# A recommendation tower on one core: a table is picked by matrix products in other tiles, and its pieces in another order

**Trace summary.** How to read it: one execution, slowest core, us unless ns; L and a number is a source line. 1 busy time by engine, 2 the same in 40 slices (tenths; PEclk the granted TensorE clock), 3 DMA queues, 4 the chain that set the end, 5 groups by cost and what they waited for, 6 DMA issues and landing times.

```text
span 532.4 us, 17298 instructions
## 1 busy us (share of the span) xinstructions
PE 507.0 (95%) x6440; PEld 415.1 (78%) x6440; DVE 265.4 (50%) x525; ACT 120.8 (23%) x217; POOL 381.4 (72%) x408
## 2 busy tenths in 40 slices
PE   0789999999999999999999999999999999999996
PEld 0577887778878788888888888788887888888784
DVE  2787736446353454536545452544636265453523
ACT  4974312211112111111211111121112111112111
POOL 6777777777777777777777777777777777777700
PEclk9989999999999999999999999999999999999999
DMA  8896221222222223221221223212222222222200
GB/s 270 238 278 184 59 76 52 54 56 57 62 58 55 55 57 75 55 58 52 61 64 52 58 54 75 58 52 59 54 75 58 54 56 54 54 57 57 52 7 2
DMA packets 26050, 39.50 MB, mean 74 GB/s; under 512 B 8151, under 2 KB 19294, under 8 KB 25966
## 3 DMA queue, kind: packets, MB, share of 16 engines
q0 software_dynamic: 12832, 26.31, 18.8%
q1 hardware_dynamic: 11550, 10.65, 6.7%
q10 hardware_dynamic: 1584, 1.44, 1.2%
HBM read 38.36 MB, written 0.01 MB: 72 GB/s over the span
## 4 chain that ended last, share of the span: by engine, by line
PE 71%; POOL 19%; issue 7%; DMA 1%; DVE 1%; ACT 0%; POOLq 0%; DVEq 0%
POOL rows L363 19%; PE acc L699 16%; PE acc L703 16%; PE acc L700 16%; PE trans L695 8%; PE gram L768 7%; PE picks L717 1%; PE picks L718 1%; PE misc L703 1%; PE misc L699 1%; PE misc L700 1%; PE misc L807 1%; DMA rows<-table,ids_sb 1%; PE misc L785 1%; DVE prod L581 0%
## 5 line engine op out<-in xcount | busy, mean ns | idle before, releaser
L363 POOL DMA_INDIRECT rows<-table,ids_sb x401 | 380.6, 949 | 123.2 <-issue 120.1
L699 PE MATMUL acc<-w_hi,emb_hi 128*128 128x512 f32 x408 | 172.8, 424 | 0.0
L703 PE MATMUL acc<-w_hi,emb_lo 128*128 128x512 f32 x408 | 162.9, 399 | 0.0
L700 PE MATMUL acc<-w_lo,emb_hi 128*128 128x512 f32 x408 | 162.2, 398 | 0.0
L561 DVE TENSOR_TENSOR emb_lo<-trans,emb_hi 128x512 fp32r<-128x512 f32 (+2 forms) x112 | 71.8, 641 | 180.9 <-ACT emb_hi L413 180.7
L413 ACT CAST emb_hi<-trans 128x512 fp32r<-128x512 f32 (+2 forms) x112 | 61.5, 549 | 335.7 <-PE trans L695 321.3
L703 PEld LDWEIGHTS acc<-w_hi,emb_lo 128*128 128x128 f32 x408 | 77.5, 190 | 19.2
L700 PEld LDWEIGHTS acc<-w_lo,emb_hi 128*128 128x128 f32 x408 | 78.1, 191 | 13.7
L699 PEld LDWEIGHTS acc<-w_hi,emb_hi 128*128 128x128 f32 x408 | 77.9, 191 | 13.7 <-issue 0.2
L695 PE MATMUL trans<-ident,rows 128*128 128x128 f32 x401 | 66.5, 286 | 19.9 <-DMA rows<-table,ids_sb 19.8
L552 DVE COPY embT<-trans 128x512 f32<-128x512 f32 (+2 forms) x112 | 72.6, 649 | 10.1 <-PE trans L695 10.1
(11 more groups left out here) (72 smaller groups left out, 343.0 us busy)
## 6 DMA issues: line engine op xcount, KB each, us to landing
side_rows<-table SPq DMA_DIRECT2D x896, 0.5 KB
w_raw<-weights SPq DMA_DIRECT2D x16, 512.0 KB, 5.6
rows<-table,ids_sb POOLq DMA_INDIRECT x401, 2.5
pick_ids_sb<-pick_ids ACTq DMA_DIRECT2D x11, 128.0 KB, 3.6
table_raw<-picked SPq DMA_DIRECT2D x2, 512.0 KB, 6.7
ids_sb<-ids SPq DMA_DIRECT2D x1, 195.0 KB, 2.6
pick_ids_sb<-pick_ids SPq DMA_DIRECT2D x1, 128.0 KB
b_sb<-b SPq DMA_DIRECT2D x1, 128.0 KB
```

Of the source, the lines that this page charges most:

```text
L363: nc.gpsimd.indirect_dma_start(rows[:, f, :], None, tables[f], bass.IndirectOffsetOnAxis(ap=ids_sb[:, tile.t * GATHERS + f:tile.t * GATHER ...
L699: nc.tensor.matmul(into, hi, weight_hi, start=first, stop=False)
L700: nc.tensor.matmul(into, hi, weight_lo, start=False, stop=False)
L703: return nc.tensor.matmul(into, lo, weight_hi, start=False, stop=final)
```

**Timings so far.**

- median of 3 runs: 535.01 us (534.86 to 535.49)
- the profiled execution: 534.24 us
- its span: 532.4 us
- mean granted TensorE clock, of full: 0.997
- PE busy: 507.0 us (95%)
- POOL busy: 381.4 us (72%)
- DVE busy: 265.4 us (50%)
- ACT busy: 120.8 us (23%)

**Computes.**

```python
e = jnp.stack([tbl_0[ids[:, 0]], ..., tbl_26[ids[:, 26]]], axis=1)      # 2048 x 27 x 128
interactions = jnp.einsum('bfd,bgd->bfg', e, e)                         # the 351 pairs above the diagonal are kept
h = concatenate([e.reshape(B, -1), pairs, dense_ctx], axis=1)           # 3456 + 351 + 16 = 3823
h = maximum(h @ W_top1 + b_top1, 0)                                     # 512
h = maximum(h @ W_top2 + b_top2, 0)                                     # 256
y = h @ W_top3                                                          # 1
```

**Change tried.**

`SECOND` names other pairs: 1, 2, 4 and 6 instead of 2, 4, 6 and 7 (counted from 0). In these pairs feature 7 comes from picks, in the others from a gather. Pair 1 is tiles 2 and 3, pair 7 is tiles 14 and 15. The pairs' number stays four, and so do the counts of gathers, picks and matmuls. The picks of pair 1 stand in tile 1, so table 0 is split in tile 1 and no longer in tile 2. Within a pair the parts of table 1 now come first and those of table 0 behind them, so that table 0 is first needed after chunk 4; the wait for the `picks` tile moves to table 1's first part with it.

```diff
-SECOND = [2, 4, 6, 7]
+SECOND = [1, 2, 4, 6]
...
 def hots_in(tile, q):
...
-    tables = picked_in(pair)
+    tables = picked_in(pair)[::-1]
...
 # in the programs of ACT and of DVE
-                    if n == 2 and q == 3:
+                    if n == 1 and q == 3:
                         split_table(0)
...
 # in pick_rows of PE
                 if part == 0:
                     pe.wait_ge(table_lo_ready[k], 1)
-                    if pair >= 1 and k == picked_in(pair)[0]:
+                    if pair >= 1 and k == 1:

                         pe.wait_ge(pick_lo_ready, pair)
                         pe.wait_ge(pick_raw_ready, 2 * pair)
```

**Estimate beforehand.** PE, busy 507.0 of 532.4 us, loses time waiting for gathered rows. Removing stops of 2.34 us, less 0.05 at tile 15, the rest costed at nothing, gives 535.0 - 2.3 = 532.7 us, range 531.7 to 534.5.

**Outcome.** The edit hardly moved the run time (-0.48%).

The changed kernel takes 532.62 us (median of 6 runs, 532.17 to 533.03) against 534.93 (534.59 to 536.1): a ratio of 0.9952, with a 95% interval of 0.9938 to 0.9966. That is 2.3 us less, as forecast, and 1.8 to 3.3 us by the interval. Its profiled execution took 532.8 us with a span of 531.0, so the two profiled executions lie only 1.4 us apart: the one of before was 0.8 us under the median of the first runs.

A forecast was written before the change was run, and what follows sets the result against it.

The forecast's parts named there:

- The four stops: PE's waits for gathered rows in tiles 2, 3 (two) and 11: 0.89, 0.89, 0.35 and 0.21 us, all to go.
- spare: How far rows are ahead of PE: start of transposes, less start of the chunk's last gather, less 2.5 us.
- Stops before 47 us "untouched": Four PE stops in tile 0 and at the door of tile 1, 18.0 us, said to stay unchanged.
- Chunk 4 of tile 15: Smallest late spare, 1.22 us, to become 0.13; a new stop of 0.05 us, within 0 and 0.2.
- The first rival: Stretched gathers make POOL 1.2 to 1.8 us later in tile 15; 533.9 to 534.4 us, chance 0.15.
- The split in tile 1: Table 0's split can stretch a chunk 5 gather by 0.6 us, 1.2 at most; spare of some 1.5 takes it.
- DVE's cover: In tile 1, low halves of chunk 4 are needed 4 us later, so DVE's extra work costs nothing.
- ids and the order: Extra ids DMA on ACT's queue: nothing, bounded by 0 and 1.45 us; order of parts and moved wait: nothing.
- The bursts: Bursts of pair products in tiles 1 to 12 stand elsewhere in PE's program; sum may move 0.9 us either way.

The follow-up runs named there:

- e_three: The kernel before with pairs 2, 4 and 6 only: pair 7 gathered, nothing in its place; 534.74 us, ratio 0.9995.
- e_early: The changed kernel with pairs 1, 4, 6 and 7, so pair 2's picks go to pair 1 and pair 7 keeps its own; 534.76 us, ratio 0.9997.
- e_k0first: The changed kernel's pairs with the order of before, table 0 first and split after chunk 0 of tile 1; 532.11 us, ratio 0.9957.
- e_split8: The changed kernel with DVE's low half of each table made by eight instructions of 128 columns instead of one of 1024; 531.16 us, ratio 0.9938.
- e_cover: The eight-piece version of the changed kernel plus twelve small copies behind table 0's split on DVE in tile 1; 531.8 us, ratio 0.994.
- e_before8: The kernel before, pairs 2, 4, 6 and 7, with the low halves of the tables in eight pieces; 534.26 us, ratio 0.9988.
- e_order: The kernel before with only the order of the parts changed, table 1 first, and the picks wait moved with it; 535.15 us, ratio 1.0002.

**Why the prediction was right, and where its steps were not.**

**The four stops** (2.34 us): three went whole and one but for 0.13, so 2.2 us came off where it was said. Chunk 0 of tile 4 starts at 143.84, where 143.7 was forecast. The accounts by spare that lead there, PE 1.92 us later and rows 1.25 and 2.5 us earlier, were then tested apart: without the early part (e_three) and without the late part (e_early) nothing that can be told is left of the gain.

That the medians differ by 2.3 us to the tenth is in part luck. The profile has terms of about 1 us that the sum did not have, the door of tile 1, chunk 4 of tile 15 and the bursts, and they go both ways.

**Stops before 47 us "untouched"**: wrong in this profile, 1.43 us against 0.37, and wrong as a premise, since the stop at the door ranges from none to 1.43 us over the twelve profiles. Of the 1.1 us by which PE went on later, 0.83 come from gather 21, held by table 1's split, and the rest from rows that took longer to land. Eight profiles have the split as one instruction. In six it starts first and the gather takes 1.69 to 1.98 us, held by 0.75 to 1.04; in two (before and e_k0first) it doesn't. The rows of the prediction thus came from the rarer case, and its sum from stops that another execution would show otherwise. The profile of before came from an execution 0.8 us under its median, the one of after from one 0.2 us over its own, so 1.4 us between the profiles and 2.3 us between the medians can both be true. That the gather that wasn't held made the execution of before fast is not shown.

**Chunk 4 of tile 15** was named as the one new place for a stop, with 0.05 us within 0 and 0.2. By the distances of starts it is 0.84 us in one profile and 1.22 in the other; with the same pairs it is 0.54 in e_k0first, 1.34 in e_split8 and nothing in e_cover. In the first profile the two sides of the spare make it 1.22 + 0.90 - 2.94 = -0.82. The term was mis-sized by POOL: its gathers in tile 15 were to be 1.25 us ahead of before and are 0.9 us ahead. Three gathers were held in tiles 0 and 1, by 1.7 us together, and two beside line 617, by 0.4, where the profile of before has one of 0.62, four beside line 617, by 0.9, and two more, by 0.25. And PE came earlier than reckoned: at chunk 3 of tile 15 it was 2.9 us ahead of its old time, of which the stops give 2.2, the first 60 bursts 1.5, and the door of tile 1 takes 1.1; some 0.3 I can't place. The stop took 0.84 back and a pause in the last burst 0.5, which leads to the 1.4 us between the spans. The first rival, rows that hold tile 15, was at work in part: not through line 617 but through the splits. The last gather starts at 504.77, not at 504.4.

**The split in tile 1**: "0.6 us, by 1.2 at most" for one gather. It was 0.36 us, and the late weight splits beside it, which I had not counted, held another by 0.49. They are no part of the change: e_before8 and e_three, with before's pairs, have two such gathers each. The spare of tile 1 took both, as said.

**DVE's cover**: the answer (nothing lost) was right, its size was not: 2.3 us, not 4, and the first to need DVE is the low half of the extras.

**ids and the order**: PE shows no stop for them in tile 1, and e_order confirms zero for the order.

**The bursts**: a spread of 0.9 us to either side was about right, sums of 41.05 to 44.19. The reason given, their place in PE's program, isn't needed: the same program has other long ones in its second profile.

The Trainium skill's rule on the port between DVE and GpSimd (page "SBUF — State Buffer", section "Who interferes with whom", where two SBUF inputs on DVE contend with a GpSimd instruction that reads SBUF) holds in these runs for table and late weight splits, whose inputs both lie in SBUF: whoever starts first decides. The early weight splits, with one input in PSUM, held none of 129 gathers. The rule showed its weight at a place where I had not applied it, the splits that the change leaves alone.

**What to carry to other kernels.**

Where two engines run at the same pace, write down for each hand-over how far ahead the supplier is, and move work by that account: shifting supply to the end and demand to the start pays, while each alone gave nothing that could be told here. Read stops of a microsecond from more than one execution before they become the terms of a sum. Beside a stream of indirect DMAs keep DVE instructions with two SBUF inputs short, or let one input lie in PSUM as the early weight splits do; what one of them costs is decided by which starts first. And ask of each stop what its two sides are: at the door of tile 1 neither the held gather nor the slow landing nor PE's clock made the stop alone.

**What the runs showed of the hardware.**

A held gather ended 0.81 to 0.83 us after the end of the DVE instruction that ran when it started, in every profile with one long instruction: after table splits of 1.22 us and after late weight splits of 0.68 alike. So it does nearly its whole work of 0.94 us only then, and being held costs whatever is left of DVE's instruction less 0.1 us. With one of the two inputs in PSUM the same instruction of 0.69 us held none of 129 gathers that started with more than 0.2 us of it left, with both in SBUF it held all 15. Eight pieces of 128 columns took 1.70 us in place of 1.22, and with them gather 21 took 0.97 us. A gather's rows landed 2.5 us after its start in the middle of the kernel, and 7.06 to 7.63 us after it in four profiles where PE stopped for them at the door of tile 1, while SP's loads of weights ran. Bursts of 64 small matmuls pause for 0.05 to 0.3 us, seldom for more, in places that change from one execution to the next, 3 us between the luckiest and the unluckiest profile.
